# Last layer of a convolution and attention network: which engine makes the tokens and the gate's operands, and where ScalarE loads its Silu table

### What does this kernel compute?

```python
x = x + _L0_conv_ref(_gn(x), ...)
x = x + _L1_conv_ref(_gn(x), L1_conv_W)      # relu(xn @ xn.T) ** 2 @ (x @ W)
x = x + _L2_conv_ref(_gn(x), L2_conv_W)
x = x + _L3_conv_ref(_gn(x), W_in, conv_w, conv_b, W_out)

def _L3_conv_ref(x, W_in, conv_w, conv_b, W_out):
    x_flat = x.reshape(B, L, C)
    xz = jnp.einsum('blc,dc->bld', x_flat, W_in)
    x_branch, z_branch = jnp.split(xz, 2, axis=-1)
    u = depthwise_causal_conv(x_branch, conv_w)      # 4 taps, 128 channels
    u = silu(u + conv_b)
    y = (u + u + u + u) * silu(z_branch)             # y1..y4 are reorderings that cancel
    return jnp.einsum('bld,cd->blc', y, W_out)
```

### What does the change do?

The tokens ahead of the own ones are made by DVE instead of GpSimd: DVE multiplies the norm's reciprocal (`rstd`) by the mask into `rstd0`, which is free by then, and two operations then normalise and mask at once. On ScalarE the four pieces of `seq`'s upper half no longer stand behind the dummy Silu, ahead of which the table is loaded: three of them stand ahead of it, the fourth behind it. ScalarE makes the high parts of `Hs` too, each behind its piece. DVE makes the lower halves of `seq` and the low parts in turns. Behind the last norm's products, 4 fillers are issued instead of 12.

```diff
-WARM_PRODUCTS = ((0, 8), (10, 3), (6, 8), (10, 12))
+WARM_PRODUCTS = ((0, 8), (10, 3), (6, 8), (10, 4))
...
         @block.gpsimd
...
-            other = half_of(1)
-            pool.wait_ge(norm_ready, LAYERS + 2)
-            nc.gpsimd.tensor_scalar(before[other, :], X[other, HT - (TAPS - 1):HT], gmean[other, 0:1], rstd[other, 0:1],
-                                    ALU.subtract, ALU.mult).then_inc(before_normed, 1)
-            pool.wait_ge(before_normed, 1)
-            nc.gpsimd.tensor_scalar(seq[0:C, 1:LEAD - 1], before[other, 1:TAPS - 1], mask[other, 0:1], None,
-                                    ALU.mult).then_inc(before_ready, 1)
-            nc.gpsimd.tensor_scalar(seq[C:2 * C, 1:LEAD], before[other, :], mask[other, 0:1], None,
-                                    ALU.mult).then_inc(before_ready, 1)
...
         @block.scalar
...
             group_std(LAYERS + 2)
 
-            nc.scalar.activation(unread[:], eps[:], ACT.Silu)
             act.wait_ge(norm_ready, LAYERS + 2)
 
             own = half_of(0)
-            for n in range(OWN):
+
+            def second_tokens(n):
                 nc.scalar.activation(seq[C:2 * C, LEAD + n * PIECE:LEAD + (n + 1) * PIECE], X[own, own_piece(n)],
                                      ACT.Identity, bias=nshift[own, :], scale=rstd[own, :]).then_inc(seq_second_ready, 1)
+
+            def high_tokens(n):
+                act.wait_ge(seq_first_ready, n + 1)
+                nc.scalar.activation(Hs[0:C, own_piece(n)], seq[0:C, LEAD - 1 + n * PIECE:LEAD - 1 + (n + 1) * PIECE],
+                                     ACT.Copy, scale=XN_SCALE).then_inc(h_hi_ready, 1)
+
+            for n in range(OWN - 1):
+                second_tokens(n)
+                high_tokens(n)
+            nc.scalar.activation(unread[:], eps[:], ACT.Silu)
+            second_tokens(OWN - 1)
+            high_tokens(OWN - 1)
             for n in range(OWN):
                 act.wait_ge(uz_ready, n + 1)
                 nc.scalar.activation(Su[n], PS[:, n, 0:PIECE], ACT.Silu, bias=dw_bias[:, 0:1])
...
         @block.vector
...
             group_norm(LAYERS + 2)
             dve.wait_ge(norm_ready, LAYERS + 2)
-            own = half_of(0)
-            for n in range(OWN):
+            own, other = half_of(0), half_of(1)
+
+            def first_tokens(n):
                 at = LEAD - 1 + n * PIECE
                 normalised(seq[0:C, at:at + PIECE], X[own, own_piece(n)], own).then_inc(seq_first_ready, 1)
+
+            first_tokens(0)
+            nc.vector.tensor_tensor(rstd0[:], rstd[:], mask[:, 0:1], ALU.mult).then_inc(masked_ready, 1)
+            dve.wait_ge(masked_ready, 1)
+            for rows, columns in ((half_of(0), TAPS - 2), (half_of(1), TAPS - 1)):
+                nc.vector.tensor_scalar(seq[rows, 1:1 + columns], X[other, HT - columns:HT], gmean[other, 0:1],
+                                        rstd0[other, 0:1], ALU.subtract, ALU.mult).then_inc(before_ready, 1)
+            first_tokens(1)
             for n in range(OWN):
                 tokens = seq[0:C, LEAD - 1 + n * PIECE:LEAD - 1 + (n + 1) * PIECE]
-                dve.wait_ge(seq_first_ready, n + 1)
-                nc.vector.tensor_scalar(Hs[0:C, own_piece(n)], tokens, XN_SCALE, None, ALU.mult).then_inc(h_hi_ready, 1)
+                if n + 2 < OWN:
+                    first_tokens(n + 2)
                 dve.wait_ge(h_hi_ready, n + 1)
                 nc.vector.scalar_tensor_tensor(out=Hs[C:2 * C, own_piece(n)], in0=tokens, scalar=XN_SCALE,
                                                in1=Hs[0:C, own_piece(n)], op0=ALU.mult, op1=ALU.subtract).then_inc(
                     h_lo_ready, 1)
```

More of the change, by code:

```diff
@@ L215, in build @@
         seq = sb("seq", [2 * C, LEAD + QT])
-        before = sb("before", [HC, TAPS - 1])
         Hs = sb("Hs", [2 * C, QT], F16)
@@ L270, in wait_weights_used @@
                 wait_split(eng, layer, step)
-        before_normed, before_ready, seq_first_ready, seq_second_ready, h_hi_ready, h_lo_ready = (
-            sem(n) for n in ("before_normed", "before_ready", "seq_first_ready", "seq_second_ready", "h_hi_ready",
+        masked_ready, before_ready, seq_first_ready, seq_second_ready, h_hi_ready, h_lo_ready = (
+            sem(n) for n in ("masked_ready", "before_ready", "seq_first_ready", "seq_second_ready", "h_hi_ready",
                              "h_lo_ready"))
```

### What does the profiler show before the change?

One profiled execution on the slowest core, in us unless ns is written; L12 is line 12 of the kernel. 1 busy time (PEld: TensorE's weight loads), 2 busy tenths in 40 slices (PEclk: granted clock), 3 DMA queues, 4 the chain that ended last, 5 costly groups with the idle time before them and its releaser, 6 DMA issues.

```text
span 529.5 us, 6339 instructions; the slowest of 8 cores (525.6 to 529.5 us)
## 1 busy us (share of the span) xinstructions
PE 518.1 (98%) x2508; PEld 232.9 (44%) x2508; DVE 434.2 (82%) x381; ACT 447.4 (85%) x416; POOL 42.7 (8%) x38
## 2 busy tenths in 40 slices
PE   7989999999999999999999999999999999999996
PEld 7375334444444444444456333444444444444454
DVE  4668858979999899979648948988999799979825
ACT  2238988999999999999947988999999999999944
POOL 4105600000000000000003900000000000000001
PEclk8979999999999999999999999999999999999999
DMA  7301100000000000000000200000000000000000
GB/s 192 92 1 25 46 1 1 0 0 1 1 0 1 2 0 1 0 1 0 1 1 11 56 5 2 0 1 1 1 0 1 0 0 1 0 2 1 1 0 20
DMA packets 5884, 6.22 MB, mean 12 GB/s; under 512 B 2080, under 2 KB 4320, under 8 KB 5856
## 3 DMA queue, kind: packets, MB, share of 16 engines
q1 hardware_dynamic: 5856, 5.84, 4.4%
HBM read 3.74 MB, written 0.26 MB: 8 GB/s over the span
## 4 chain that ended last, share of the span: by engine, by line
PE 91%; DVE 3%; SPq 2%; DMA 1%; ACT 1%; issue 1%
PE PS L904 25%; PE PS L888 22%; PE PS L889 21%; PE PS L918 17%; PE PS L815 2%; PE PS L823 1%; DMA strips<-in_strips_dram 1%; PE PS L946 1%; DVE X L668 1%; PE PS L839 1%; DVE bn L584 1%; DVE X L581 1%; DVE strips L511 0%; SPq L305 0%; SPq L293 0%
## 5 line engine op out<-in xcount | busy, mean ns | idle before, releaser
L440 ACT ACTIVATE R<-PS 128x1024 f32<-128x1024 f32 x256 | 250.5, 1052 | 26.0 <-PE PS L889 26.0
L888 PE MATMUL PS<-XS 128*128 128x512 f16 x512 | 194.4, 380 | 0.3
L449 ACT ACTIVATE P<-R 128x2048 f32<-128x2048 f32 x100 | 194.2, 1945 | 0.0
L889 PE MATMUL PS<-XR,XS 128*128 128x512 f16 x512 | 194.0, 379 | 0.0
L649 DVE TENSOR_TENSOR Pl<-P,Ph 128x2048 f16<-128x2048 f32 x78 | 178.8, 2292 | 2.7
L645 DVE CAST Ph<-P 128x2048 f16<-128x2048 f32 x78 | 95.2, 1221 | 38.9 <-ACT P L449 37.7
L904 PE MATMUL PS<-Ph,TS 128*128 128x512 f16 x312 | 118.2, 379 | 0.0
L904 PE MATMUL PS<-Pl,TS 128*128 128x512 f16 x312 | 118.2, 379 | 0.0
L918 PE MATMUL PS<-P,TW 128*64 128x512 f32 x400 | 95.1, 603 | 0.0
L888 PEld LDWEIGHTS PS<-XS 128*128 128x128 f16 x512 | 50.0, 98 | 91.5 <-ACT R L440 18.4
L889 PEld LDWEIGHTS PS<-XR,XS 128*128 128x128 f16 x512 | 50.1, 98 | 53.8
(11 more groups left out here) (118 smaller groups left out, 197.5 us busy)
## 6 DMA issues: line engine op xcount, KB each, us to landing
strips<-in_strips_dram SPq DMA_DIRECT2D x3, 512.0 KB, 7.2
XR<-XS SPq DMA_DIRECT2D x20, 64.0 KB, 2.0
X<-in_x_dram SPq DMA_DIRECT2D x4, 256.0 KB, 3.5
strips<-in_strips_dram SPq DMA_DIRECT2D x1, 640.0 KB, 7.6
XS<-XR SPq DMA_DIRECT2D x8, 64.0 KB, 1.9
out_dram<-X SPq DMA_DIRECT2D x4, 64.0 KB, 2.0
consts<-in_constants_dram SPq DMA_DIRECT2D x1, 213.0 KB, 5.8
w_diag<-in_L_conv_W_dram SPq DMA_DIRECT2D x4, 16.0 KB, 3.6
```

Of the source, the lines that this page charges most:

```text
L440: nc.scalar.activation(Rr[step % R_SLOTS][:, e * 2 * BANK:(e + 1) * 2 * BANK], PS[:, bank:bank + 2, :].rearrange("p z n -> p (z n)"), ACT. ...
L449: nc.scalar.activation(Pp[step % P_SLOTS], Rr[step % R_SLOTS], ACT.Square).then_inc(sq_done, 1)
L888: mm(PS[:, bank, :], keys, XS[:, queries], start=True, stop=False)
L889: ins = mm(PS[:, bank, :], keys, XR[:, queries], start=False, stop=True)
```

### How fast was the old version?

| | before |
|---|---|
| time, median of 3 runs | 532.56 us (532.11 to 532.61) |
| time of the profiled execution | 531.42 us |
| its span on the slowest core | 529.5 us (all cores 525.6 to 529.5) |
| PE / DVE / ACT / POOL busy, share of the span | 98% / 82% / 85% / 8% |
| share of PE in the chain that ended last | 91% |
| granted TensorE clock, core 0 to 7 | 0.990 to 0.994 of full speed |

### What was expected?

TensorE sets the pace ahead of the last layer; at the end ScalarE's queue delays the first Silu. 521.9 + 1.3 + 4.25 = 527.45 against 527.12, so +0.3 us: 532.9 us, range 531.9 to 534.1.

### What happened to the run time?

New time over old: 1.002, so close to no change.

| | before | after |
|---|---|---|
| time, median of 20 runs each | 531.82 us | 532.73 us |
| ratio to the kernel before | 1 | 1.002, 95% interval 1.0013 to 1.0027 |
| span of the profiled execution, slowest core | 529.5 us | 530.1 us |
| last stage (start of the norm's square root to end of the last addition), slowest core | 11.48 us | 12.61 us |
| in it, to the first Silu | 4.97 us | 6.84 us |

What follows compares the result with a forecast made beforehand.

Steps and rivals of the forecast that it cites:

- TensorE's head start: Last stage: without the GpSimd token chain TensorE waits some 1.5 us less for its first piece, lost behind the table load.
- TensorE's order: Last stage: the first output product is issued ahead of the fourth piece, so TensorE waits for the first gated piece.
- The mis-sized term: ScalarE from norm to first Silu: pieces 2.07 us, four high parts at 0.3 to 0.45, load 1.28, dummy 0.20.
- The other term: From the first output product to the last addition's end: 4.45 us before, less some 0.2 us with the change.
- The wait between first Silu and first output product: Last stage: the first gated piece, which the first output product needs, comes about 1.3 us after the first Silu.
- The clock: TensorE's idle stretches of about 1.4 and 1.8 us might lower the granted clock; last products then cost 0.6 to 1.5 us more.
- The strongest other way: Table load placed right behind the square root, first Silu at about 520.7, time 531.7 us; faster was given 0.07.

### Why was the prediction right?

The forecast was 532.9 us (531.9 to 534.1), 0.3 us slower than before; measured were 532.73 us and a ratio of 1.002 (1.0013 to 1.0027). Direction and mechanism were right, but the loss was under-sized: about 1 us (0.7 to 1.4) instead of 0.3. That the time itself came within 0.2 us is luck in part. The forecast stood on 532.56 us, the median of three runs of the kernel before, and the median of 20 is 531.82; a base that was 0.74 us too high made up for a loss that was too small.

**Main cause.** The change puts the 1.28 us load of ScalarE's Silu table, with its dummy Silu of 0.20 us, and four high parts of 0.42 us between the norm and the first Silu. Before, the load ran while DVE finished the norm, and DVE made the high parts. The first Silu therefore begins 6.84 us after the start of the norm's square root instead of 4.97, and the stage from there to the last addition takes 12.61 us instead of 11.48. These 1.13 us agree with the loss of 0.7 to 1.4 us measured for the whole kernel. It takes both. With the load alone put back ahead of the norm, and the high parts still on ScalarE, the first Silu came at 5.93 us and the stage took 11.70 us, 0.22 us more than before. With the high parts alone given back to DVE, and the load still behind the third piece, the first Silu came at 4.93 us, as early as before. The stage then took 11.33 us on the one core whose clock stayed up; on the other seven the clock fell, the stage took 11.79 to 12.41 us, and the kernel took 1.0011 times as long as before (1.0002 to 1.0020). With 12 fillers as well, all eight cores took 11.32 to 11.34 us. So either of the two alone costs 0.2 us or nothing at full clock, and the loss cannot be shared out between them: taking back the load's place saves 0.91 us, taking back the high parts 1.28 us. The rows of before fit this: ScalarE had stood idle there for 1.11 us ahead of its first Silu, which is room for the late load (1.48 us with its dummy Silu, less the 0.60 us by which the first piece begins earlier) but not for the high parts as well.

**TensorE's head start is real, but ends in a wait.** The prediction said that taking the tokens ahead of the own ones away from GpSimd would let TensorE begin about 1.5 us earlier, and that it would then wait. It began 1.33 us after the norm instead of 2.4, so 1.1 us earlier, and stood still for 2.01 us ahead of its first output product. Had it begun 1.1 us later, it would still have waited about 0.9 us there (an estimate from these two numbers; no run took the head start away alone).

**How the late Silu reaches the end.** The prediction named TensorE's order: the first output product stands ahead of the products of piece 3, the last of the four pieces, and from it to the end everything is left to do. That held. With the output products behind all four pieces, and ScalarE's queue unchanged, the stage took 11.47 us on the cores at full clock, as long as before the change, although the first Silu was as late (6.84 us); the kernel's ratio was 1.0002 (0.9994 to 1.0011). With the change, the late first Silu reaches the end through the product ahead of piece 3 that waits for it. How much the same order would have given the kernel before is not shown.

**The mis-sized term.** The prediction set ScalarE's work from the norm to the first Silu at about 5.05 us: four pieces at 0.52 us each, as they take in a row, high parts at 0.3 to 0.45, load and dummy. It measured 5.64 us (516.33 to 521.97). In turns, a piece and a high part do not overlap: a pair takes 1.06 us. With three pieces and then three high parts the pieces began 0.49 us apart and the high parts 0.31, and the first Silu came 0.54 us earlier, so this is most of the 0.59 us. The Trainium skill, page "ScalarE: Activation LUTs", section "What ACT_TABLE_LOAD costs", says that activations back to back overlap by about 93 ns. That agrees with pieces in a row (0.59 us long, 0.49 us apart); for pieces and high parts in turns the measurement differs and decides, for there the next began 0.02 to 0.03 us after the end of the one ahead.

The other term was a saving of 0.2 us between the first output product and the end: it did not come. From 523.29 to 527.74 it took 4.45 us, the same as before. The wait between first Silu and first output product was right, with 1.3 us forecast and 1.32 measured. The two misses together, 0.59 and 0.2 us, are the 0.8 us between the stage's growth of 1.13 us and the forecast of 0.3.

**The clock.** The prediction expected TensorE to stand idle for about 1.4 and 1.8 us, and gave a fall of the granted clock, should one follow, 0.6 to 1.5 us on the last products. The idle stretches were 1.57 and 2.01 us. In the profiled execution the clock did fall on six of eight cores, from 1.00 to 0.50, that is from 2.4 to 1.2 GHz, but during pieces 0 to 2, behind a stretch in which TensorE had waited 1.57 us for DVE after only four fillers. There it was hidden behind ScalarE's queue: five of these cores had a stage of 12.61 to 12.64 us, one of 13.42. With 12 fillers again the clock stayed at 1.00 through pieces 0 to 2, and the kernel took the same time, 1.0019 times as long as before (1.0009 to 1.0029). At full clock the stage took 12.61 us with 4 fillers and 12.60 to 12.63 us with 12, so the fewer fillers are not the cause of the loss. (Where the first Silu is not late they do cost: with the high parts on DVE, 11.79 to 12.41 us on seven cores with 4 fillers, 11.33 us on all with 12.) With 12 fillers five cores fell after the wait for the first output product instead, and their stage took 13.75 to 14.20 us. That is 1.1 to 1.6 us more, about the price that the prediction had named; the slowest core of that execution was not one of them.

**The strongest other way**, a load that stays right behind the square root, did not occur: it began at 519.51, 0.01 us behind the third high part, in the order of the program. The prediction gave this way a first Silu about as early as before and 531.7 us, 0.9 us less than the base it stood on. The kernel with the load put back there shows that it would not have come so: its first Silu came at 5.93 us against 4.97 before, for the four high parts stay ahead of it, and the kernel took 1.0008 times as long as before (0.9999 to 1.0018). The Trainium skill, page "ScalarE: Activation LUTs", section "What ACT_TABLE_LOAD costs", puts the load at 1283 ns, and the trace agrees with 1.28 us; it adds a drain of about 1380 ns to every switch to a different table set, and this trace differs and decides, with 0.01 us from the end of the operation ahead to the load and 0.01 us from the load to the next one.

Left open is in which executions and on which cores the clock falls, for each kernel was profiled in one execution. The gain of giving the tokens ahead to DVE is small by itself: with the high parts on DVE and 12 fillers, and the load still behind the third piece, the stage took 11.33 us on all cores and the ratio was 0.9995 (0.9986 to 1.0004), no difference that can be told from none.

### What carries over to other kernels?

A table load is free only in time that the engine has to spare. Here that was ScalarE's wait for the norm or, with the high parts left to DVE, the time ahead of its first Silu, which then came at 4.93 us with the load behind three pieces. A late load and four high parts together were more than the queue had room for, and the first Silu came at 6.84 us. Before an engine is relieved, look at what the next engine in the order will wait for: the end moved with the first gated piece, not with the first product. TensorE takes its products in the order of the program, so one late operand held up everything behind it (2.01 us): put what is ready (piece 3) ahead of what is late (the first output product).

### What did the runs show of the hardware?

- Activations on ScalarE of one kind in a row overlap, and two kinds in turns need not. Identity pieces (64x256, scale and bias by pointer) took 0.59 us and began 0.49 us apart, Copy pieces took 0.42 us and began 0.31 us apart, while Identity and Copy in turns left 0.02 to 0.03 us between end and start. Silu behind Copy did overlap (it began at 521.97, ahead of 522.07, the end of the Copy); Silu behind Identity did not (520.51 against 520.48, with the high parts on DVE and 12 fillers). Why is not settled here.
- Eight fillers more or fewer moved the fall of the clock. With 4, TensorE stood still for 1.57 us behind them, and six of eight cores then ran pieces at 0.50 (three to seven in the four other kernels with 4 fillers); with 12 none did in that stretch. But with 12 fillers and a later wait of 2.02 us, five cores fell to 0.50 there. With neither of these waits (high parts on DVE and 12 fillers) all eight cores stayed at 1.00. Each of these counts is from one execution.
- At 0.50 the four float32 products of one piece took 2.05 us instead of 1.10.
